# Staged rows in DRAM laid out by chunk and group of four tiles

## What was changed

`s_dram` and `su_dram` have the shape (chunk, group, partition, tile in the group, column) instead of (tile, partition, column). The store of a quad and its load back are then plain copies of one contiguous block; for each partition the four tiles' 344 values lie side by side (5,504 B). A whole row of a tile (`s_row`, `row_in`) is gathered from eight pieces of 1,376 B for each partition, through the new function `tile_rows`; before, it was 11,008 contiguous bytes.

```diff
-        s_dram = dram("s_dram", (NT, P, I), FP32)
-        su_dram = dram("su_dram", (NT, P, I), FP32)
+        s_dram = dram("s_dram", (NCH, NB, P, BT, CW), FP32)
+        su_dram = dram("su_dram", (NCH, NB, P, BT, CW), FP32)
...
+        def tile_rows(src, tile):
+            return src[:, tile // BT, :, tile % BT, :].rearrange("c p n -> p c n")
...
             def s_row(tile, k):
-                sp.dma_start(a_row[k], s_dram[tile]).then_inc(s_full[k], 16)
+                sp.dma_start(a_row[k].rearrange("p (c n) -> p c n", c=NCH), tile_rows(s_dram, tile)).then_inc(s_full[k], 16)
...
-                sp.dma_start(s_stage[k % 2],
-                             s_dram[BT * tq:BT * (tq + 1)].rearrange("t p (c n) -> p t c n", c=NCH)[:, :, c - NCH, :])\
-                    .then_inc(stage_full[k % 2], 16)
+                sp.dma_start(s_stage[k % 2], s_dram[c - NCH, tq]).then_inc(stage_full[k % 2], 16)
...
             def row_in(tile):
-                sp.dma_start(S[:, tile % BT, 0:I], su_dram[tile]).then_inc(row_full[tile % BT], 16)
+                sp.dma_start(S[:, tile % BT, 0:I].rearrange("p (c n) -> p c n", c=NCH), tile_rows(su_dram, tile))\
+                    .then_inc(row_full[tile % BT], 16)
...
                 dst, cc = (s_dram, c) if c < NCH else (su_dram, c - NCH)
-                pool.dma_start(dst[BT * tq:BT * (tq + 1)].rearrange("t p (c n) -> p t c n", c=NCH)[:, :, cc, :],
-                               stage[k % 2]).then_inc(stored[k % 2], 16)
+                pool.dma_start(dst[cc, tq], stage[k % 2]).then_inc(stored[k % 2], 16)
```

## The computation

```python
s = silu(einsum('bsh,ih->bsi', x, w_gate))       # x after a layernorm
k = int(0.5 * I)
_, idx = top_k(-abs(s), k)                       # per row of 2752
s[rows, idx] = 0.0
s = s * einsum('bsh,ih->bsi', x, w_up)
y = einsum('bsi,hi->bsh', s, w_down)
x = x + layernorm(y)
x = x + layernorm(ffn(layernorm(x)))             # dequantised gate, up, down
```

## The kernel as it stood

| what | value |
|---|---|
| time, median of 3 runs | 3110.1 us (3108.47 to 3110.4) |
| the profiled execution's own time | 3104.54 us |
| its span | 3102.7 us |
| TensorE busy | 2861.2 us (92%) |
| VectorE busy | 2055.3 us (66%) |
| ScalarE busy | 1263.3 us (41%) |
| GpSimd busy | 221.2 us (7%) |
| TensorE busy from 600 to 850 us | 179.80 of 250 us, granted clock 0.85 |
| TensorE busy from 1800 to 2250 us | 447.74 of 450 us, granted clock 1.00 |

### Its profile

One profiled execution on the slowest core, in us unless ns is written; L12 is line 12 of the kernel. 1 busy time (PEld: TensorE's weight loads), 2 busy tenths in 40 slices (PEclk: granted clock), 3 DMA queues, 4 the chain that ended last, 5 costly groups with the idle time before them and its releaser, 6 DMA issues.

```text
span 3102.7 us, 45299 instructions
## 1 busy us (share of the span) xinstructions
PE 2861.2 (92%) x19842; PEld 1971.4 (64%) x19842; DVE 2055.3 (66%) x2748; ACT 1263.3 (41%) x1289; POOL 221.2 (7%) x201
## 2 busy tenths in 40 slices
PE   7977787995589899999999999999999999999998
PEld 5654455663356578744589854489854489864477
DVE  7655666695699847679878769887868886041101
ACT  3332333474447436254635353643533652011100
POOL 1000000021122330000000000000000000000000
PEclk9988899997799999999999999999999999999999
DMA  5566666754353453423234433325243323322222
GB/s 196 177 196 201 205 227 238 262 180 161 135 212 119 137 206 144 169 95 145 102 156 150 158 116 145 129 100 197 88 171 142 119 104 149 119 90 101 109 112 92
DMA packets 84262, 469.58 MB, mean 151 GB/s; under 512 B 7008, under 2 KB 29792, under 8 KB 57184
## 3 DMA queue, kind: packets, MB, share of 16 engines
q1 hardware_dynamic: 67168, 404.80, 36.4%
q0 software_dynamic: 16896, 61.87, 5.1%
HBM read 358.65 MB, written 108.00 MB: 150 GB/s over the span
## 4 chain that ended last, share of the span: by engine, by line
PE 71%; DVE 12%; DMA 10%; ACT 3%; issue 2%; POOL 1%; SPq 0%; ACTq 0%; DVEq 0%; POOLq 0%
PE psum L1174 69%; DVE search_rows L937 4%; DMA rows<-in_wd_a 3%; DMA rows<-in_wg_a 2%; DMA wda_dram<-rows 2%; PE psum L1164 2%; DVE candidates L947 1%; POOL y_rows L528 1%; ACT y_rows L608 1%; DVE weights L822 1%; DMA rows<-in_wu_a 1%; DVE rows L890 1%; DMA search_rows<-in_sd 1%; ACT rows L594 1%; DVE junk L937 1%
## 5 line engine op out<-in xcount | busy, mean ns | idle before, releaser
L1174 PE MATMUL psum<-weights,transposed 128*128 128x256 f16 (+2 forms) x14592 | 1870.2, 291 | 131.4 <-ACT y_rows L602 123.8
L1174 PEld LDWEIGHTS psum<-weights,transposed 128*128 128x128 f16 (+1 forms) x14592 | 1441.3, 99 | 549.5 <-issue 74.3
L1174 PE MATMUL psum<-transposed,weights 128*128 128x512 f16 (+1 forms) x4608 | 921.2, 363 | 23.3 <-DVE transposed L799 13.6
L1174 PEld LDWEIGHTS psum<-transposed,weights 128*128 128x128 f16 x4608 | 453.5, 99 | 488.8 <-issue 24.6
L608 ACT ACTIVATE junk<-search_rows,candidates 128x2752 uint8<-128x2752 f32 x192 | 495.9, 2583 | 242.3 <-DVE candidates L947 205.0
L937 DVE TENSOR_SCALAR_CACHE_REDUCE junk<-search_rows,candidates 128x2752 uint8<-128x2752 f32 x186 | 572.3, 3077 | 4.4
L1088 DVE SCALAR_TENSOR_TENSOR y_rows<-psum,hb_scales,y_rows 128x512 f32<-128x512 f32 x88 | 66.0, 750 | 315.0 <-PE psum L1174 314.9
L602 ACT ACTIVATE y_rows<-psum,unscales 128x344 f32<-128x344 f32 x256 | 134.9, 540 | 277.9 <-PE psum L1174 268.4
L608 ACT ACTIVATE y_rows<-search_rows,candidates 128x2752 uint8<-128x2752 f32 x64 | 165.5, 2585 | 67.3 <-DVE candidates L947 60.8
L937 DVE TENSOR_SCALAR_CACHE_REDUCE search_rows<-search_rows,candidates 128x2752 uint8<-128x2752 f32 x62 | 190.8, 3078 | 1.9
L707 ACT ACTIVATE y_rows<-psum,unscales 128x512 f32<-128x512 f32 x88 | 59.6, 677 | 303.1 <-PE psum L1174 303.1
(11 more groups left out here) (115 smaller groups left out, 1495.5 us busy)
## 6 DMA issues: line engine op xcount, KB each, us to landing
weights<-wgu_dram SPq DMA_DIRECT2D x44, 2048.0 KB, 7.9
weights<-wda_dram SPq DMA_DIRECT2D x16, 2816.0 KB, 10.6
weights<-wdb_dram SPq DMA_DIRECT2D x16, 2816.0 KB, 9.5
rows<-in_wd_a SPq DMA_DIRECT2D x16, 1408.0 KB, 12.7
s_dram<-y_rows POOLq DMA_DIRECT2D x32, 688.0 KB, 8.6
search_rows<-s_dram SPq DMA_DIRECT2D x16, 1376.0 KB, 7.9
weights<-s_dram SPq DMA_DIRECT2D x32, 688.0 KB, 4.7
su_dram<-y_rows POOLq DMA_DIRECT2D x32, 688.0 KB, 7.8
```

Of the source, the lines that this page charges most:

```text
L1174: last = nc.tensor.matmul(PS[:, 4 + bank, at:at + width], lhs(hx, hw, kb, m), rhs(hx, hw, kb, m), start=n == 0, stop=n == 3 * blocks - 1)
```

## Timing with the edit

Run time stayed within half a per cent, up by 0.18%.

| | before | after |
|---|---|---|
| median of 20 runs | 3108.3 us (3101.04 to 3111.17) | 3112.62 us (3109.28 to 3120.44) |
| ratio, 95% interval | | 1.0018 (1.0011 to 1.0025) |
| the profiled execution: time, span | 3104.54, 3102.7 us | 3117.06, 3115.3 us |
| TensorE busy, 600 to 850 us | 179.80 us | 174.87 us |
| TensorE's last matmul ends, to the end of the span | 3090.95, 11.75 us | 3098.66, 16.64 us |

The change costs about 5.6 us by the ratio (3.4 to 7.8 us by its interval). The profiled execution of after took 4.4 us more than the median of its kernel and that of before 3.8 us less, so the difference of the two spans, 12.6 us, overstates the loss.

The account below looks back on a forecast made before the run. From about 596 to 1180 us the chain of threshold search, counts and transfers was taken to bound the kernel, TensorE behind it. Minus 12 us plus 9 us gave about 3107 us, next to no change; range 3093 to 3120 us.

Parts of the forecast that it names:

- The stores keep few packets, so I expect little of them: Second sweep: stores keep 192 packets for 0.70 MB, so little gain expected; of the last one perhaps 2 us.
- The store of down weights lands 1.1 us earlier seven times, 8 us: Second sweep, seven rounds: 5,504 B pieces in the staged load ahead bring the landing 1.1 us earlier, about 8 us.
- 2 us from the loads of up weights, 2 us from the last store of the product: On the chain: two later loads behind staged loads gain 2 us; the last store, 13.06 us, perhaps 2 us.
- 9 us lost by the gathers of whole rows: Rows in 1,376 B pieces: first two cost 4 to 5 us, next pair about 2, evacuations 2 on average.
- Behind the second sweep TensorE itself sets the end: Behind the stretch where TensorE waits for ScalarE: TensorE sets the end, so transfers that grow there should cost nothing.
- minus 12 and plus 9: Whole kernel: the sum's gains from stores and loads, 12 us, against losses from gathered rows, 9 us; about 3107 us.

## Looking back

### Why the prediction was wrong

The prediction was 3107 us, next to no change; measured were 3112.62 us, with a ratio of 1.0018 (1.0011 to 1.0025), a small but clear loss. That this lies inside the stated range is no merit of the mechanism: of the two places where the time was lost, the sum had one with the wrong sign and the other not at all.

The main cause is the store of the product's quads in its new, joined form (one run of 5,504 B for each partition instead of four pieces of 1,376 B). With the new layout for the product alone the kernel took 3118.44 us, ratio 1.0027 (1.0017 to 1.0036); with the whole change, but the product's store in four pieces again by 64 bytes of padding, 3102.23 us, ratio 0.9985 (0.9976 to 0.9994). The joined store costs in two places:

- In the rounds of the second sweep. GpSimd's store enters the DMA engines a little earlier and has larger packets (5.5 KB against 4.0 KB on average), and where GpSimd's and SyncE's queue both had work they got as many packets each (50 and 50 in 2 us). It lands after 10.8 us instead of 12.5 us, where nobody waits for it; SyncE's store of down weights, for which ScalarE does wait, lands later: seven of them took 67.40 us instead of 64.68 us. In all eight traces that have the seven on the chain they took 66.2 to 70.0 us with the joined product store and 63.15 to 64.68 us with four pieces. With the joined store put off by about 2 us in these rounds the first five took 43.55 us instead of 48.24 us, and the kernel 3108.08 us, ratio 0.9998 (0.9989 to 1.0007). That is less than the 46.04 us of before, so it shows that the two stores compete, and not that the earlier entry alone is to blame.
- At the very end. GpSimd's closing instruction, a drain behind the last output store, took 7.901 us instead of 3.004 us, 4.9 us more; 5.454 us with the product alone joined, 3.576 us with s alone. No other instruction of the program runs then. In nine traces the time from TensorE's last piece of 86.5 us to the end of the span is 457.2 to 458.1 us plus the drain, so it counts in full. With the changed kernel's quads untouched, but the stores of the intermediate result x1 cut into strips, the drain took 2.759 us, and the kernel 3109.69 us, ratio 1.0008 (0.9999 to 1.0017).

Step by step:

- "The stores keep few packets, so I expect little of them": this is the step that failed. It asked whether the store itself becomes faster and not whom a faster store takes the engines from. A transfer off the chain was made faster, and the chain's own transfer paid.
- "The store of down weights lands 1.1 us earlier seven times, 8 us": wrong in sign for the whole change. The slow first slices of a round were put down to packets under 2 KB; with 64 such packets instead of 576 the first four still ran at 165, 142, 267 and 259 GB/s, and only the fifth was faster (398 instead of 221 GB/s). The gain of larger pieces in the staged load is small: with the new layout for s alone the seven stores took 63.15 us instead of 64.68 us, 0.2 us each, and the kernel 3105.3 us, ratio 0.9993 (0.9984 to 1.0002).
- "2 us from the loads of up weights, 2 us from the last store of the product": 1.16 us more in place of the first, 0.47 us less for the second.
- "9 us lost by the gathers of whole rows": mis-sized by most or all of it. (By the prediction's own rates 1.4 MB takes 2.1 us longer, not 2.3 us.) With gathers alone (28,672 packets more) the kernel took 3105.43 us, ratio 0.9992 (0.9983 to 1.0001). VectorE's wait for the first two rows was 7.3 us in place of 7.1 us, GpSimd's wait behind four gathered rows 25.9 us in place of 25.5 us. The rate of 250 GB/s is that of the same slow first slices. Beside the joined stores the gathers may cost a little: one load of up weights, new on the chain of the changed kernel with 14.60 us, landed after 10.9 us with whole rows, and the stretch around it was 1.4 us longer than before; the times (ratio 1.0011 without gathers, 1.0018 with them) do not resolve it.
- "Behind the second sweep TensorE itself sets the end": true up to the last matmul, but not of the 11.75 us behind it, which became 16.64 us.

The two wrong terms, minus 12 and plus 9, nearly cancelled, which made the sum look safe; the terms that decided were not in it. That the sum came within 6 us of the measured time is luck. In the two profiled executions the stretch from the first round to TensorE's own chain (703.18 to 1029.18 us before, 705.12 to 1036.03 us after) grew by 4.9 us and the drain by 4.9 us, more than the 5.6 us of the ratio; single executions differ by several microseconds (the changed kernel's from 3109.28 to 3120.44 us), and the trace of after is of an execution above its kernel's median, that of before of one below. The drain's length was the same to the nanosecond wherever the stores had the same form, and it counts in full, so it is likely the larger part; what the rounds cost in the median is known only roughly. From the start of the first of the seven stores of down weights to TensorE's own chain the traces have 321.36 to 322.49 us in four kernels with the product in four pieces, and 324.23 to 328.93 us in four with the joined store not put off. Open too is why the kernel with the product's four-piece store is 4.7 us faster than before by its ratio, when its seven stores of down weights gained 0.6 us and its drain lost 0.57 us. In its trace the lead is there long before the first store of the product: the first load of up weights on the chain starts at 523.73 us, against 528.13 us before. The changed kernel runs the same instructions up to there and has 530.23 us, so single executions differ that much in the first sweep, and a difference of a few microseconds between two traces is no measure of an edit.

### What to carry to other kernels

Before a transfer that nobody waits for is made faster, look which transfer with a waiter shares the engines at that moment: here, when both queues were busy, the one with the larger packets won, and a delay of the transfer without a waiter was worth more than its speed. Do not read a slow start of a burst as the price of small pieces, unless a burst with large pieces starts faster. Look at what lies between the last transfer's landing and the end of the span too; it is in no list of busy groups.

### What the runs showed of the hardware

- Pieces of 1,376 B instead of 11,008 B in 32 loads of 1376 KB (28,672 packets more) made no difference to the time beside quad stores in four pieces: ratio 0.9992 (0.9983 to 1.0001).
- GpSimd's drain at the end depends on the form of the stores that GpSimd issued long before, to the nanosecond: 3.004 us with the stores of s and of the product both in four pieces (two kernels), 3.576 us with s joined (two kernels), 5.454 us with the product joined (one), 7.901 us with both (three kernels), 2.759 us with both joined and x1 in strips (one). The differences from 3.004 us are 7, 30, 60 and minus 3 times 81.6 ns; that suggests a fixed step for each of a number of stores, which was argued from these numbers alone. Why a store should add a step is open: no run shows a ring of stores being cleared, and the forecast from such a rule missed for x1 in strips (1.2 us expected, 2.759 us measured).
- The issue of the product's joined store on GpSimd took 0.594 to 0.597 us in the median, that in four pieces 0.792 us (0.726 us with the padding), and the joined one has moved more early on: in the third 2 us of the first round 0.25 MB with only the product new and 0.13 MB with the whole change, against 0.07 MB before. That fewer pieces to write down are the reason is likely, but was not tried.
